# Loading and turning the first context range ahead of the first pack in a two-layer cross-attention kernel

## The edit

The load queue takes context range 0 of half 0 first, then the first pack (rows of x and W_mem) and the mask, then range 1, and the gate weights behind it; range 2 keeps its place. TensorE turns range 0 before it makes the queries, turns range 1 before the gate weights, and takes the scores of range 1 before it turns range 2. ScalarE and VectorE follow in their lists. The short stand-in matmuls (`keep_busy`) move, and one more is there. The lists of the loop hold the same operations as before in other places; some that were cut in pieces are whole. Cut here: the loop's lists after their first tiles.

```diff
             def load_ctx(h, c):
                 load(ctx[:, h, c].rearrange("p j t e -> p (j t e)"), ctx_in[h, c], ctx_arrived[h][c])
 
-            load(pack1[:, :], xt_wmem, pack1_in)
-            load(mrow[:, :], mask, mrow_in)
             for j in range(J):
                 load(ctx[:, 0, 0, j].rearrange("p t e -> p (t e)"), ctx_in[0, 0, :, j * 4 * E:(j + 1) * 4 * E],
                      first_ctx[j])
+            load(pack1[:, :], xt_wmem, pack1_in)
+            load(mrow[:, :], mask, mrow_in)
+            load_ctx(0, 1)
             load(pack2[:, :], gate_w, pack2_in)
-            load_ctx(0, 1)
             load_ctx(0, 2)
             load(pack3[:, :], gate_rows_in, pack3_in)
...
             # ScalarE, front
-            act.wait_ge(v_flag, 1)
-            act.dma_start(flag_row[0:1, :], flags[:, :]).then_inc(flag_in, 16)
             turned_in(0)
+            turned_in(1)
             exp0_own(0)
-            turned_in(1)
             turned_in(2)
+            exp0_own(1)
             probs0_in(0, 0)
             context_hi(0)
-            exp0_own(1)
             exp0_own(2)
             weights0()
             probs0_in(0, 2)
+            act.wait_ge(v_flag, 1)
+            act.dma_start(flag_row[0:1, :], flags[:, :]).then_inc(flag_in, 16)
             values_hi(0)
-            gate(0)
-            squares(0)
             act.wait_ge(pack4_in, 16)
             nc.scalar.activation(gates[:, :], gates_in, ACT.Tanh).then_inc(a_gate, 1)
+            gate(0)
+            context_hi(1)
+            squares(0)
             rows_in(0)
-            context_hi(1)
             queries_in(0, (0,))
...
             # VectorE, front
             v.memset(warm[:, :], 1.0).then_inc(v_warm, 1)
-            any_attended()
+            turned_in(0)
             dve.wait_ge(pe_q0, 1)
             v.tensor_scalar(q0T[:, :], ps[:, 6, 0:HALVES * 128], float(D) ** -0.5, None, ALU.mult).then_inc(v_q0, 1)
-            find_general()
-            turned_in(0)
+            any_attended()
+            turned_in(1)
+            maximum0(0, 0)
             dve.wait_ge(pe_wz, 1)
             v.tensor_copy(wmz[:, 0, :], ps[:, 5, 0:D]).then_inc(v_wz, 1)
-            maximum0(0, 0)
-            turned_in(1)
+            maximum0(0, 1)
             turned_in(2)
-            maximum0(0, 1)
             maximum0(0, 2)
             greatest0(0)
             probs0_in(0, 1)
             dve.wait_ge(pack3_in, 16)
             v.tensor_scalar(wmz[:, 1, :], wmT, 0.5, None, ALU.mult).then_inc(v_wz, 1)
+            find_general()
             weighted_sum0()
...
             fuse(0)
+            hat(0)
             dve.wait_ge(flag_in, 16)
             v.tensor_reduce(slow_row[:, :], flag_row[:, :], AX.X, ALU.max).then_inc(v_slow, 1)
-            hat(0)
             rows_in(0)
+            maxima0(1)
             rms(0)
-            maxima0(1)
+            sums0(1)
+            queries_lo(0, 0)
             probs0_in(1, 0)
-            queries_lo(0, 0)
-            sums0(1)
             probs0_in(1, 2)
             queries_lo(0, 1)
...
             # TensorE, loop, first tiles
                 probs_T(0)
                 probs_T(1)
+                probs_T(2)
                 contexts0_T(1)
-                probs_T(2)
                 score_tile(5)
                 projections0(1)
+                probs_T(3)
                 score_tile(6)
-                probs_T(3)
+                score_tile(7)
                 attend(0)
-                score_tile(7)
                 score_tile(8)
+                score_tile(9)
                 rows1(1)
-                score_tile(9)
                 probs_T(4)
-                queries1(1, 0, range(0, 3))
+                probs_T(5)
+                queries1(1, 0)
...
             # TensorE, front
             warm_up()
+            gate_bias(0)
+            turn(0)
+            keep_busy(2, 2)
             queries0()
-            gate_bias(0)
-            keep_busy(2, 2)
-            turn(0)
-            gate_weights()
+            keep_busy(2, 1)
             scores0(0, (0,))
             turn(1)
+            gate_weights()
+            scores0(0, (1,))
             turn(2)
             probs0_T(0, (0,))
-            scores0(0, (1, 2))
+            scores0(0, (2,))
             contexts0(0, 0)
             probs0_T(0, (1, 2))
-            gate_rows(0, (0,))
             contexts0(0, 1)
             contexts0(0, 2)
+            gate_rows(0, (0,))
             contexts0_T(0)
+            keep_busy(2, 1)
             gate_rows(0, (1,))
             projections0(0)
             scores0(1)
...
             gate_bias(1)
             rows1(0)
             gate_rows(1, (1,))
-            keep_busy(2, 1)
             queries1(0, 0)
```

More of the change, by code:

```diff
@@ L551, in fast @@
                 probs_hi(1)
-                exp_tile(4)
                 probs_hi(2)
@@ L555, in fast @@
                 squares(1)
+                exp_tile(4)
+                exp_tile(5)
+                probs_hi(3)
+                rows_in(1)
+                exp_tile(6)
+                exp_tile(7)
                 outputs_in(0)
-                probs_hi(3)
-                exp_tile(5)
-                rows_in(1)
                 probs_hi(4)
-                exp_tile(6)
                 out_weights_hi(0)
-                exp_tile(7)
+                queries_in(1, (0,))
                 exp_tile(8)
-                queries_in(1, (0,))
+                probs_hi(5)
                 exp_tile(9)
-                probs_hi(5)
                 probs_hi(6)
+                exp_tile(10)
                 probs_hi(7)
                 outputs_in(1)
-                exp_tile(10)
+                queries_hi(1, 0)
                 exp_tile(11)
-                queries_hi(1, 0)
+                exp_tile(12)
                 probs_hi(8)
+                probs_hi(9)
+                outputs_in(2)
+                exp_tile(13)
+                queries_in(1, (1,))
                 out_weights_hi(1)
-                exp_tile(12)
-                probs_hi(9)
-                queries_in(1, (1,))
                 probs_hi(10)
                 probs_hi(11)
-                outputs_in(2)
-                exp_tile(13)
-                exp_tile(14)
+                out_weights_hi(2)
                 queries_hi(1, 1)
@@ L586, in fast @@
                 probs_hi(12)
-                exp_tile(15)
+                exp_tile(14)
                 probs_hi(13)
                 outputs_in(4)
+                exp_tile(15)
                 exp_tile(16)
                 exp_tile(17)
+                outputs_in(5)
+                out_weights_hi(3)
+                probs_hi(14)
                 exp_tile(18)
-                probs_hi(14)
+                exp_tile(19)
+                exp_tile(20)
                 probs_hi(15)
-                outputs_in(5)
                 probs_hi(16)
[L597 to L604, removed]
                 exp_tile(21)
                 exp_tile(22)
+                probs_hi(17)
+                values_in(0, 0, True)
+                exp_tile(23)
+                values_in(0, 1, True)
+                probs_hi(18)
+                probs_hi(19)
                 outputs_in(6)
-                probs_hi(19)
-                exp_tile(23)
+                probs_hi(20)
                 exp_tile(24)
                 exp_tile(25)
-                probs_hi(20)
                 exp_tile(26)
+                outputs_in(7)
                 probs_hi(21)
+                exp_tile(27)
                 probs_hi(22)
                 probs_hi(23)
-                outputs_in(7)
-                exp_tile(27)
                 outputs_in(8)
@@ L928, in fast @@
                 probs_lo(1)
+                probs_lo(2)
                 masked(5)
-                probs_lo(2)
                 fuse(1)
                 masked(6)
-                hat(1)
                 masked(7)
                 reciprocal(4)
+                hat(1)
                 normalise(4)
-                rows_in(1)
                 reciprocal(5)
                 normalise(5)
+                rows_in(1)
                 masked(8)
+                masked(9)
+                reciprocal(6)
+                normalise(6)
                 probs_lo(3)
-                reciprocal(6)
-                masked(9)
                 probs_lo(4)
-                normalise(6)
+                masked(10)
+                masked(11)
                 reciprocal(7)
-                masked(10)
                 normalise(7)
                 reciprocal(8)
-                masked(11)
+                normalise(8)
+                reciprocal(9)
                 probs_lo(5)
-                normalise(8)
                 probs_lo(6)
-                probs_lo(7)
-                masked(12)
-                reciprocal(9)
                 normalise(9)
                 queries_lo(1, 0, (0,))
+                masked(12)
+                masked(13)
+                probs_lo(7)
                 reciprocal(10)
-                probs_lo(8)
```

(106 more changed lines are left out.)

## The program it belongs to

```python
# layer 0: memory attention with a gate, x is (32, 56, 256)
memory_proj = ctx @ W_mem.T
attn = softmax(x @ memory_proj.T / sqrt(256))
context = attn @ memory_proj
gate = sigmoid(concat(x, context) @ W_gate.T + b_gate)
x = rmsnorm(x + gate * context, norm_w)
# layer 1: 16 heads of 64, masked keys get the lowest float32
q = layernorm(x) @ Wq * 64 ** -0.5
k, v = split(ctx @ Wkv)
out = softmax(where(mask, q @ k.T, lowest)) @ v
x = x + tanh(attn_gate) * (out @ Wo)
x = x + tanh(ff_gate) * (gelu(layernorm(x) @ W1) @ W2)
```

## Where the time went without the edit

| | |
|---|---|
| time, median of 3 runs | 116.64 us (115.81 to 116.90) |
| the profiled execution, its own time | 115.99 us |
| its span on the slowest core | 114.2 us (112.9 to 114.2 over the cores) |
| TensorE matmul busy | 107.5 us, 94% |
| VectorE busy | 72.7 us, 64% |
| ScalarE busy | 62.8 us, 55% |
| GpSimd busy | 25.6 us, 22% |
| DMA | 12.03 MB, most of it in the first 40 us |
| granted TensorE clock | 1.00 on every core |

### Profiler output for the unedited kernel

How to read it: one execution, slowest core, us unless ns; L and a number is a source line. 1 busy time by engine, 2 the same in 40 slices (tenths; PEclk the granted TensorE clock), 3 DMA queues, 4 the chain that set the end, 5 groups by cost and what they waited for, 6 DMA issues and landing times.

```text
span 114.2 us, 2416 instructions; the slowest of 8 cores (112.9 to 114.2 us)
## 1 busy us (share of the span) xinstructions
PE 107.5 (94%) x858; PEld 94.2 (82%) x858; DVE 72.7 (64%) x221; ACT 62.8 (55%) x159; POOL 25.6 (22%) x36
## 2 busy tenths in 40 slices
PE   6978699899999999999999999999999999999991
PEld 6844557527988788899799999899999999999990
DVE  0552466376439789899979989979989804051101
ACT  5120587034596555679895787897865626311300
POOL 3200041617995600604032000080002000010000
DMA  2899999999979300000000630000000000000011
GB/s 61 251 273 291 308 317 306 349 244 261 294 267 336 146 0 0 0 6 0 0 0 0 224 149 3 0 6 0 0 0 0 6 0 3 0 3 6 0 57 49
DMA packets 3634, 12.03 MB, mean 105 GB/s; under 512 B 413, under 2 KB 930, under 8 KB 3234
## 3 DMA queue, kind: packets, MB, share of 16 engines
q1 hardware_dynamic: 3608, 11.83, 33.4%
q10 hardware_dynamic: 10, 0.00, 0.0%
HBM read 11.57 MB, written 0.26 MB: 104 GB/s over the span
## 4 chain that ended last, share of the span: by engine, by line
PE 82%; DMA 6%; DVE 5%; issue 2%; SPq 1%; ACT 1%; DVEq 1%
PE ps L1282 8%; PE ps L1349 7%; PE ps L1243 6%; DMA pack<-in_gate_w 6%; PE ps L1295 5%; PE ps L1163 5%; PE ps L1271 5%; PE ps L1296 4%; PE ps L1297 4%; PE ps L1272 4%; PE ps L1273 4%; PE ps L1311 3%; PE ps L1369 3%; PE ps L1194 3%; PE ps L1358 3%; PE ps L1257 3%
## 5 line engine op out<-in xcount | busy, mean ns | idle before, releaser
L484 ACT ACTIVATE ctxT<-ctxT,cmin 128x375 f32<-128x375 f32 x28 | 16.9, 608 | 2.6 <-DVE cmin L831 2.6
L831 DVE CUSTOM_DVE_ANT_0 ctxT<-ps,mbias 128x375 f32<-128x375 f32 x28 | 14.9, 540 | 1.8 <-PE ps L1273 1.2
L848 DVE TENSOR_TENSOR pT_lo<-ps,pT_hi 125x384 fp32r<-125x384 f32 x28 | 15.1, 550 | 0.9 <-ACT pT_hi L491 0.5
L491 ACT ACTIVATE pT_hi<-ps 125x384 fp32r<-125x384 f32 x28 | 13.1, 489 | 3.1 <-PE ps L1282 3.1
L1282 PE MATMUL ps<-ident,ctxT 128*125 128x128 f32 x84 | 13.4, 276 | 0.0
L842 DVE TENSOR_SCALAR ctxT<-ctxT,rsum 128x375 f32<-128x375 f32 x28 | 12.9, 461 | 0.3
L1282 PEld LDWEIGHTS ps<-ident,ctxT 128*125 128x125 f32 x84 | 11.7, 187 | 0.4 <-issue 0.2
L1295 PE MATMUL ps<-pT_hi,cn_hi 125*128 125x256 f32 (+1 forms) x36 | 11.5, 320 | 0.0
L1271 PE MATMUL ps<-cT_hi,q_hi 128*128 128x376 f32 x28 | 11.0, 392 | 0.3 <-DVE cmin L831 0.2
L1296 PE MATMUL ps<-pT_lo,cn_hi 125*128 125x256 f32 (+1 forms) x36 | 10.8, 301 | 0.0
L1297 PE MATMUL ps<-pT_hi,cn_lo 125*128 125x256 f32 (+1 forms) x36 | 10.8, 300 | 0.0
(11 more groups left out here) (137 smaller groups left out, 225.1 us busy)
## 6 DMA issues: line engine op xcount, KB each, us to landing
ctx<-in_ctx SPq DMA_DIRECT2D x5, 512.0 KB, 18.6
ctxT<-in_ctxt SPq DMA_DIRECT2D x3, 500.0 KB, 11.6
w_shared<-in_wq SPq DMA_DIRECT2D x2, 512.0 KB, 14.6
wo<-in_wo SPq DMA_DIRECT2D x1, 1024.0 KB, 22.2
ctxT<-in_w SPq DMA_DIRECT2D x1, 1024.0 KB, 7.4
w_shared<-in_w SPq DMA_DIRECT2D x1, 1024.0 KB, 6.4
ctx<-in_ctx SPq DMA_DIRECT2D x2, 256.0 KB, 4.5
wkT<-in_wkt SPq DMA_DIRECT2D x1, 512.0 KB, 15.5
```

Source lines behind the costliest of these rows:

```text
L484: nc.scalar.activation(v, v, ACT.Exp, bias=cmin[:, n:n + 1], scale=-1.0, accum_out=sums[:, n:n + 1]).then_inc(a_exp, 1)
L831: v.tensor_tensor_reduce(out=sc[:, n % RING, :], in0=ps[:, SB[n % 2], ODD:ODD + CH], in1=mbias[:, b, :], scale=-1.0, scalar=-NEG, op0=ALU. ...
L848: v.tensor_tensor(pT_lo[0:KP, u % 2, :, cols], transposed(n), pT_hi[0:KP, u % 2, :, cols].bitcast(fp32), ALU.subtract).then_inc(v_pT, 1)
```

## Forecast, written ahead of the run

Up to about 21 us a chain of transfers, turns, score maxima, exponentials and context sums bounds the time, then TensorE. 116.64 - 0.9 (front) - 0.3 (loop orders, shorter vector queue) = 115.4 us, range 114.1 to 116.9.

## Timing with the edit

The edit cost 1.9% of the run time.

The changed kernel takes 118.6 us (median) against 116.38 us before, 1.0189 times as long, 95% interval 1.0159 to 1.0218: slower by 1.9%, where a gain of 1.2 us was forecast.

A forecast was written before the change was run, and what follows sets the result against it.

The forecast's parts named there:

- the first context transpose: End of the front, at 21.36 us before: expected 0.7 to 1.2 us earlier, about 0.9.
- TensorE's wait of 1.12 us for the gate weights: Front, ahead of the first scores: the 1.12 us wait goes, but this is not a gain at the end.
- The turn of context range 2: Front: same bytes stand before its load, so it still starts near 12.9 us, after 0.89 us idle until 12.91.
- Half of the 1.90 us of scores behind that turn: Front: scores of range 1 now run before range 2's turn, so 0.95 us leaves the chain.
- The last exponential: ScalarE, front: comes perhaps 0.2 to 0.8 us before 16.99, as range 1's exponential precedes the 0.83 us key rounding.
- Behind that transpose TensorE was to have no gap: From the first context transpose on: TensorE has work without gaps, so the shift of about 0.9 us should last.
- The new loop orders: Loop: with the shorter vector queue at the first score tiles, may give another 0.3 us.
- the strongest way to a loss: Loop: order holds TensorE at vector or scalar copies, some ten drains of 0.2 us and more, 117.9 us; slower 0.14.

## Afterwards

### Why the prediction was wrong

The forecast expected the first context transpose 0.9 us earlier and another 0.3 us from the loop, and put no price on TensorE's rate in the front. That rate is the main cause of the loss. Before, the warm-up matmuls ended at about 5 us and the queries, full 128-row matmuls, came right behind; all eight cores were at full rate by 7 us. The change puts the one-row gate bias and the turn of the first context range in that place, since the pack with the queries' operands now comes behind that range. On four of eight cores of the profiled execution TensorE then stayed at the lower level to about 10.2 us, turns taking 1.93 instead of 1.07 us and queries 1.91 instead of 1.13, and first scores came at 10.94 us against 8.57 to 9.41 on the other four. Only the slowest core counts.

In the kernel before, bias and turns of the identity put there, with no load moved, brought the same on four cores and 0.8% (0.4 to 1.1%). In the changed kernel four more warm-up matmuls took the late rise away on all cores, and the slowest core's span fell to 115.9 to 116.3 us from 116.2 to 117.1 (118.6 to 117.8 us in the medians; the intervals of the ratios overlap). With the loop's old lists in both, a longer warm-up, the bias behind the queries and three stand-ins left out brought the changed front from 118.18 us, 1.0183 times the kernel before, to 116.49 us, 1.0006 times (0.9961 to 1.0051). That last step changed several things together, so its 1.7 us is not the price of the rate alone.

The Trainium skill, "TensorE: Matmul & The Clock Gate", section "Part 1: The HAM clock gate", says that TensorE starts at 1.2 GHz, goes up to 2.4 GHz after a spell of work, and that the moment of this differs from run to run, by about half a microsecond either way. The trace agrees on the two levels and on a moment that differs, not on how far: in one execution it came at about 5 us on core 6 and at about 10.2 us on core 4, with TensorE at work all the time on core 4. By their spans the slow cores were partly others in the next run.

Point by point:

- TensorE's wait of 1.12 us for the gate weights was to go. It went, and won nothing. The forecast took every row of the front at the length it had on one core of before, whose queries took 1.03 us, and put the loss of rate at nothing without asking what the engine does while its rate is still low. This is the step that turned the sign: queries took 1.91 us on four cores, and the first scores there came 1.5 to 2.4 us behind those of the other four.
- The turn of context range 2 was still to start near 12.9 us, held by its load. It started at 12.52 to 13.36 us on the four cores with an early rise and at about 14.9 on the others, but no longer for the load. The queries, whose pack now comes behind range 0, start at 6.96 to 7.76 us on those four cores, where they started at 4.56 to 5.07 before, and from there TensorE's list runs nearly without a gap up to that turn. A wait was exchanged for TensorE's own list as the limit.
- Half of the 1.90 us of scores behind that turn was to leave the chain, and the first context transpose to come 0.9 us earlier. On core 6, at full rate, the way from the turn of range 2 to that transpose fell from 8.44 to 8.19 us only, and the transpose came at 20.77 us, against 20.78 before. The last exponential began there 0.15 us earlier (16.26 us against 16.41), not 0.2 to 0.8. The scores of range 1 had covered VectorE's 0.68 us copy of the turned keys; now TensorE waits 0.38 us for it. And four small steps of the search for the general case, moved on VectorE to just ahead of the sums, hold those up by about 0.5 us: the copy before them began at 17.21 us (17.20 before), the sums at 18.54 (18.01 before), as VectorE's timeline of core 6 shows, of after and then of before:

```profile
18.04 0.14 DVE L703 TENSOR_REDUCE any_s<-any_f 4x1 f32<-4x3 f32 x1
...
18.45 0.15 DVE L708 TENSOR_TENSOR flags<-any_s 4x1 int32<-4x1 f32 x1
18.54 0.16 DVE L738 TENSOR_TENSOR ws<-s,w 128x3 f32<-128x3 f32 x1
```

```profile
18.01 0.15 DVE L738 TENSOR_TENSOR ws<-s,w 128x3 f32<-128x3 f32 x1
```

  These two parts were read from the trace and not tried one by one. So the new front had no gain to give at full rate either: with only the loop's lists put back, the fastest core of an execution was about 0.8 us slower than in the kernel before (113.5 to 113.7 us against 112.5 to 112.9).
- Behind that transpose TensorE was to have no gap, so that a shift lasts. On three of the late cores (2, 4 and 7) it grew, by 0.3 to 0.7 us up to the first score tile. The flag for the general case is fetched later than before (issued at 20.95 us on core 4, at 6.72 before), while the large loads run, and VectorE waits for it ahead of the rows that TensorE needs. In the chain of waits of core 4 the fetch takes 8.39 us, and TensorE idles 0.50 us at its end (0.58 on core 2, 0.21 on core 7):

```profile
20.95 8.39 DMA flag_row<-flags
29.34 0.02 issue
29.36 0.14 DVE slow_row L1088
29.51 0.31 DVE lnT L811
...
29.96 3.80 PE ps L1243 x32
```

- The new loop orders were to give 0.3 us. They take 0.7 to 0.85 us on every core, 55.75 against 56.59 us between first score tile and first hidden matmul on core 6, and as much behind the untouched front, where the time rose by 0.4% (between none and 0.8%). The forecast had named this as the strongest way to a loss, by some ten pauses between matmuls ("drains") of 0.2 us and more and 117.9 us in all; it measured less than half of that. The busy time does not show them: TensorE reads busy for all but 0.5 us of the loop in either order. The starts do: the stretch holds the same 445 matmuls in both, and the times from one start to the next, summed by kind and compared with before on each core, grow by 0.86 to 0.88 us behind the transposes of the probabilities and by 0.35 to 0.40 behind the last product of the value sums, and shrink by 0.37 to 0.41 behind the first of the three score products. Which wait makes them longer was not tried.

Together: the latest first score tile of a core moved from 35.34 to 37.64 us, 2.3 us, of which 1.6 stood at the context transpose (21.48 and 23.07 us on these cores), and the loop adds 0.7. Of these 3.0 us the profiled execution shows all (118.95 against 115.99) and the medians 2.2.

### What to carry to other kernels

In this kernel the first microseconds of TensorE's list were not only work but also what brought its rate up: before early dense matmuls are moved behind transposes or one-row matmuls, look on every core at what stands behind the warm-up, and compare the lengths of like rows, since the slowest core sets the time. A wait that ends is a gain only if the next thing in line is ready; lay out the list up to the next transfer and see whether the engine itself has become the limit. In a loop in which TensorE reads 99% busy, judge an order by the length of the loop.

### What the runs showed of the hardware

On core 4 TensorE was busy for all of the 5.10 us from 5.20 to 10.30, with the bias, turns, stand-ins and queries, and stayed at the lower level until about 10.2 us; the granted clock reads 1.00 there, as on core 6, which did the same work at full rate (columns: stretch, length, busy time of TensorE, of its weight loads, of VectorE, ScalarE and GpSimd, granted clock, share and GB/s of the transfers):

```profile
5.20:10.30 5.10, 5.10 (x20) 4.51 (x20) 0.68 (x1) 0.59 (x1) 0.00 (x0) 1.00 0.96 308
```

```profile
5.20:10.30 5.10, 4.80 (x30) 3.46 (x31) 2.71 (x3) 0.59 (x1) 0.00 (x0) 1.00 0.98 298
```

Core 6 started 30 matmul instructions in that time, core 4 20.
